# Cross-attention's values with the turned probabilities as weights, in full fp32

**Trace summary.** How to read it: one execution, slowest core, us unless ns; L and a number is a source line. 1 busy time by engine, 2 the same in 40 slices (tenths; PEclk the granted TensorE clock), 3 DMA queues, 4 the chain that set the end, 5 groups by cost and what they waited for, 6 DMA issues and landing times.

```text
span 2550.9 us, 37884 instructions
## 1 busy us (share of the span) xinstructions
PE 2472.0 (97%) x13656; PEld 2123.4 (83%) x13656; DVE 1713.0 (67%) x3539; ACT 1532.6 (60%) x3277; POOL 572.4 (22%) x480
## 2 busy tenths in 40 slices
PE   8999999999999999999999999999999999978897
PEld 6888888888888888888888888888888888866786
DVE  4566666666777765556877766566777777776665
ACT  5655555655666665555666665556665656556563
POOL 3201110221112131211111231311212111363452
PEclk9999999999999999999999999999999999989899
DMA  8344444452422345334323345235232343511143
GB/s 314 103 163 159 142 144 159 140 177 100 134 98 81 104 139 185 110 117 133 96 84 104 122 133 190 100 105 175 96 103 81 120 129 126 173 54 58 59 149 99
DMA packets 168984, 322.42 MB, mean 126 GB/s; under 512 B 20320, under 2 KB 78432, under 8 KB 166240
## 3 DMA queue, kind: packets, MB, share of 16 engines
q1 hardware_dynamic: 168800, 320.00, 38.0%
HBM read 250.74 MB, written 69.21 MB: 125 GB/s over the span
## 4 chain that ended last, share of the span: by engine, by line
PE 83%; ACT 7%; DVE 6%; POOL 2%; issue 1%; DMA 0%; SPq 0%; DVEq 0%; POOLq 0%
PE ps L723 23%; PE ps L596 10%; PE ps L737 9%; PE ps L810 6%; PE ps L580 5%; PE ps L613 5%; PE ps L697 3%; PE ps L667 3%; PE ps L665 3%; PE ps L668 3%; PE ps L666 3%; PE ps L664 3%; PE ps L687 2%; PE ps L757 2%; ACT prob L934 1%; ACT r_turn L913 1%
## 5 line engine op out<-in xcount | busy, mean ns | idle before, releaser
L723 PE MATMUL ps<-wvo,outT 128*128 128x512 f32 x3072 | 744.9, 396 | 7.3 <-DVE cq L1295 3.3
L723 PEld LDWEIGHTS ps<-wvo,outT 128*128 128x128 f32 x3072 | 566.0, 188 | 136.2 <-issue 13.7
L934 ACT ACTIVATE prob<-ps,nmax 128x512 f32<-128x512 f32 (+3 forms) x512 | 268.0, 526 | 337.6 <-DVE nmax L1240 331.7
L1315 DVE TENSOR_TENSOR y<-ps,y 128x512 f32<-128x512 f32 x512 | 329.9, 680 | 65.2 <-PE ps L723 61.9
L1615 POOL TENSOR_TENSOR r_turn<-r_turn,sin 128x512 f32<-128x512 f32 x64 | 82.8, 1293 | 991.9 <-ACT r_turn L913 991.9
L596 PE MATMUL ps<-cq,wabs 128*128 128x512 f32 x1152 | 298.6, 403 | 0.3 <-DVE cq L1295 0.3
L941 ACT ACTIVATE prob<-prob,rinv 128x512 f32<-128x512 f32 (+3 forms) x512 | 246.2, 552 | 59.7 <-DVE rinv L1492 59.7
L737 PEld LDWEIGHTS ps<-pT,kv 128*128 128x128 f32 x1536 | 245.4, 188 | 35.5 <-DVE y L1315 4.8
L737 PE MATMUL ps<-pT,kv 128*128 128x512 f32 (+3 forms) x1536 | 262.2, 320 | 7.5 <-DVE y L1315 4.1
L1240 DVE TENSOR_REDUCE nmax<-ps 128x1 f32<-128x512 f32 (+3 forms) x512 | 251.6, 491 | 17.5
L596 PEld LDWEIGHTS ps<-cq,wabs 128*128 128x128 f32 x1152 | 208.1, 189 | 39.9 <-issue 0.6
(11 more groups left out here) (172 smaller groups left out, 4539.2 us busy)
## 6 DMA issues: line engine op xcount, KB each, us to landing
wvo<-keep_o SPq DMA_DIRECT2D x192, 512.0 KB, 5.3
wabs<-keep_q SPq DMA_DIRECT2D x288, 192.0 KB, 2.5
keep_o<-wvo SPq DMA_DIRECT2D x64, 512.0 KB, 5.3
wv_raw<-wvp SPq DMA_DIRECT2D x16, 1152.0 KB, 6.9
keep_q<-wabs SPq DMA_DIRECT2D x96, 192.0 KB, 2.8
pw_raw<-wdm SPq DMA_DIRECT2D x30, 512.0 KB, 3.8
wq_raw<-wqp SPq DMA_DIRECT2D x32, 256.0 KB, 2.6
y<-x SPq DMA_DIRECT2D x4, 2048.0 KB, 10.5
```

The source lines that it names most:

```text
L723: last = nc.tensor.matmul(dst, outT[oi][:, p % 2, hh, P * i:P * i + P], wvo[wi][:, hh, SEQ * g:SEQ * g + SEQ], start=(hh == 0 and c == 0), ...
L934: nc.scalar.activation(prob[:, PCOL[i]:PCOL[i] + P * (i + 1)], ps[:, bk, c0:c0 + P * (i + 1)], ACT.Exp, bias=nmax[:, i:i + 1], accum_out=r ...
L1315: nc.vector.tensor_tensor(dst, full(name), dst, ALU.add).then_inc(drained[bank_of(name)], 1)
```

**Starting point.**

| what | value |
|---|---|
| median of 3 runs | 2549.3 us (2548.05 to 2551.91) |
| profiled execution, time / span | 2552.69 us / 2550.9 us |
| granted clock, mean | 0.989 |
| TensorE matmul / VectorE / ScalarE busy | 2472.0 (97%) / 1713.0 / 1532.6 us |
| chain that ended last, share of TensorE | 83% |
| values `xv` (L775), 192 matmuls, busy | 53.1 us |
| turning back `xo` (L784), 256 matmuls, busy | 22.8 us |
| VectorE low halves of `xpT` (L1205), 64, busy | 41.2 us, 685 ns each |
| ScalarE copies to `avT` (L1071), 64, busy | 35.9 us, 585 ns each |
| ScalarE high halves of `xpT` (L1075), 64, busy | 34.5 us, 594 ns each |

**Computes.**

```python
def _L0_xattn_ref(q, k, v, start_pos, mask):       # q: x (4,512,1024); k = v: ctx (4,64,256)
    xq = q.reshape(b, s, N_KV_HEADS, N_REP, HEAD_DIM)
    xk = k.reshape(b, t, N_KV_HEADS, HEAD_DIM)
    xv = v.reshape(b, t, N_KV_HEADS, HEAD_DIM)
    scores = jnp.einsum('bsgrd,btgd->bgrst', xq, xk) / math.sqrt(HEAD_DIM)
    scores = scores + mask
    probs = jax.nn.softmax(scores.astype(jnp.float32), axis=-1).astype(q.dtype)
    out = jnp.einsum('bgrst,btgd->bsgrd', probs, xv)
    return out.reshape(b, s, N_HEADS * HEAD_DIM)
...
x = _layernorm(x + _L0_attn_ref(x, ...), axis=-1)
x = _layernorm(x + _L0_xattn_ref(x, ctx_1024, ctx_1024, 0, mask_SxS2_ff0), axis=-1)
x = _layernorm(x + _L0_ffn_ref(x, ...), axis=-1)
```

**Change tried.** The turned probabilities, 128x128 a block, become the weights, and the 66 columns of the context block move. Both are full fp32 and are not split, so the low halves of probabilities and context go. The result has rows on partitions, so the stage `xo` and the copy to `avT` go, and VectorE divides straight from the bank of `xv`. The new `xv` stands at the head of the step after `xp`, where `xo` stood; the residual, statistics, norm and store of a unit come one step earlier.

```diff
-X_STAGES = ("xT", "xs", "xp", "xv", "xo")
+X_STAGES = ("xT", "xs", "xp", "xv")
...
-    for stage in ("xo", 0, 1, "turns", "xs", 2, 3, "ti", "xT", "xv", "xp"):
+    for stage in ("xv", 0, 1, "turns", "xs", 2, 3, "ti", "xT", "xp"):
...
-        xpT = [[sb(f"xpT{k}{i}", [P, SB, P], F32R) for i in range(2)] for k in range(2)]
...
+        xpT = [sb(f"xpT{k}", [P, SB, P], F32) for k in range(2)]
+        vb = sb("vb", [P, GROUPS // 2, VCOL], F32)
...
                 def cross_values(c, u):
-                    pe.wait_ge(vb_lo, c + 1)
+
+                    pe.wait_ge(vb_set, 3 * c + 3)
+                    pe.wait_ge(vb_ld, 32 * (c + 1))
                     for k in range(2):
                         settled(("xp", c, u, k))
                         dst = claim(("xv", c, u, k))
-                        for q, (pi, vi) in enumerate(PASSES):
-                            last = nc.tensor.matmul(dst[:VCOL, :], vb[vi][:, 2 * (u // SB) + k, :], xpT[k][pi][:],
-                                                    start=(q == 0), stop=(q == 2))
-                        last.then_inc(filled, 1)
-
-                def turn_cross_values(c, u):
-                    for k in range(2):
-                        settled(("xv", c, u, k))
-                        dst = claim(("xo", c, u, k))
                         for r in range(REP):
-                            last = nc.tensor.transpose(dst[:, VCOL * r:VCOL * r + VCOL], avT[:, k, P * r:P * r + P],
-                                                       ident[:VCOL, :VCOL])
+                            last = nc.tensor.matmul(dst[:, VCOL * r:VCOL * r + VCOL], xpT[k][:, r, :], vb[:, 2 * (u // SB) + k, :],
+                                                    start=True, stop=True)
                         last.then_inc(filled, 1)
...
-                    cross("xo", turn_cross_values)
+                    cross("xv", cross_values)
                     if out:
                         outputs(n - 2, (0, 1))
...
                     cross("xT", turn_rows)
-                    cross("xv", cross_values)
                     ffn(OUTER, down)
                     cross("xp", turn_cross_probs)
...
-                    u = unit_at(l, "xv")
-                    if u is not None:
-                        for k in range(2):
-                            name = ("xv", c, u, k)
-                            nc.scalar.copy(avT[:, k, :], full(name)[:VCOL, :]).then_inc(drained[bank_of(name)], 1)
                     u = unit_at(l, "xp")
                     if u is not None:
                         for k in range(2):
-                            nc.scalar.copy(xpT[k][0][:], full(("xp", c, u, k)).rearrange("p (r s) -> p r s", r=REP)).then_inc(xp_hi, 1)
+                            name = ("xp", c, u, k)
+                            nc.scalar.copy(xpT[k][:], full(name).rearrange("p (r s) -> p r s", r=REP)).then_inc(drained[bank_of(name)], 1)
...
-                    u = unit_at(l, "xp")
-                    if u is not None:
-                        for k in range(2):
-                            name = ("xp", c, u, k)
-                            dve.wait_ge(xp_hi, 2 * (UNITS * c + u) + k + 1)
-                            lo(xpT[k][1][:], ring_ap(name).rearrange("p (r s) -> p r s", r=REP), xpT[k][0][:], drained[bank_of(name)])
```

More of the change, by code:

```diff
@@ L65 @@
 UNIT_STEP = [3 + 3 * u // 2 for u in range(UNITS)]
-X_STAGES = ("xT", "xs", "xp", "xv", "xo")
-X_END = UNIT_STEP[-1] + 8
+X_STAGES = ("xT", "xs", "xp", "xv")
+X_END = UNIT_STEP[-1] + 7
 KEY_STEP = (2, UNIT_STEP[SB])
@@ L274, in decoder_program @@
         side = place["at"]
-        xpT = [[sb(f"xpT{k}{i}", [P, SB, P], F32R) for i in range(2)] for k in range(2)]
-        avT_at = place["at"]
-        avT = sb("avT", [VCOL, 2, SEQ], F32)
-        vb_raw = sb("vb_raw", [P, GROUPS // 2, VCOL], F32, at=avT_at)
+        xpT = [sb(f"xpT{k}", [P, SB, P], F32) for k in range(2)]
+        vb = sb("vb", [P, GROUPS // 2, VCOL], F32)
         av = sb("av", [P, SEQ], F32)
-        vb = [sb(f"vb{i}", [P, GROUPS // 2, VCOL], F32R) for i in range(2)]
-        side_end = place["at"]
+        side_end = place["at"] = max(place["at"], side + 4 * (2 * (QL + KVL) + KQ * P + 2 * (KVL + DM)))
         lg_at = place["at"]
@@ L363, in decoder_program @@
         kc_ld, vb_ld, mk_ld = sem("kc_ld"), sem("vb_ld"), sem("mk_ld")
-        x_const, kb_zero, kb_hi, kb_lo, vb_set, vb_hi, vb_lo = (sem(s) for s in (
-            "x_const", "kb_zero", "kb_hi", "kb_lo", "vb_set", "vb_hi", "vb_lo"))
+        x_const, kb_zero, kb_hi, kb_lo, vb_set = (sem(s) for s in ("x_const", "kb_zero", "kb_hi", "kb_lo", "vb_set"))
         x1_stat, x1_mean, x1_var, x1_root, x1_done = (sem(s) for s in ("x1_stat", "x1_mean", "x1_var", "x1_root", "x1_done"))
         x2_stat, x2_mean, x2_var, x2_root, x2_done = (sem(s) for s in ("x2_stat", "x2_mean", "x2_var", "x2_root", "x2_done"))
-        xT_hi, xp_hi, xmax, xsub, xexp, xinv, xres = (sem(s) for s in (
-            "xT_hi", "xp_hi", "xmax", "xsub", "xexp", "xinv", "xres"))
+        xT_hi, xmax, xsub, xexp, xinv, xres = (sem(s) for s in ("xT_hi", "xmax", "xsub", "xexp", "xinv", "xres"))
         x2_st = sem("x2_st")
@@ L511, in step @@
                             for k in range(2):
-                                sp.dma_start(vb_raw[CTX * k:CTX * k + CTX, :, XD * k:XD * k + XD],
+                                sp.dma_start(vb[CTX * k:CTX * k + CTX, :, XD * k:XD * k + XD],
                                              ctx_in[c].rearrange("t (q k d) -> k t q d", k=2, d=XD)[k]).then_inc(vb_ld, 16)
-                        u = unit_at(l, 7)
+                        u = unit_at(l, 6)
                         if u is not None and u >= SB:
@@ L1051, in cross_early @@
                                              scale=rstd1[:]).then_inc(x1_done, 1)
-                    u = unit_at(l, 6)
+                    u = unit_at(l, 5)
                     if u is not None and u >= SB:
@@ L1170, in step @@
                             cross_keys_high(c, KEY_STEP.index(l))
-                        if l == 2:
-                            act.wait_ge(vb_ld, 32 * (c + 1))
-                            nc.scalar.copy(vb[0][:], vb_raw[:]).then_inc(vb_hi, 1)
                     if 0 <= m < N and m % 2 == 0:
@@ L1328, in cross_sums @@
                 def cross_sums(c, l):
-                    u = unit_at(l, "xo")
+                    u = unit_at(l, "xv")
                     if u is not None:
@@ L1334, in cross_sums @@
                             dve.wait_ge(xres, t)
-                        turned = [full(("xo", c, u, k))[:, 0:REP * VCOL].rearrange("p (r c) -> p r c", c=VCOL) for k in range(2)]
+                        turned = [full(("xv", c, u, k))[:, 0:REP * VCOL].rearrange("p (r c) -> p r c", c=VCOL) for k in range(2)]
                         sums = [rs[:, 2 * REP * k:2 * REP * k + 2 * REP].rearrange("p (r k) -> p r k", k=2) for k in range(2)]
@@ L1339, in cross_sums @@
                         for k in range(2):
-                            name = ("xo", c, u, k)
+                            name = ("xv", c, u, k)
                             dve.wait_ge(xinv, 2 * t + k + 1)
@@ L1402, in cross_late @@
                         stats(y[:, c % 2, u, :], st1, mv1, nm1, ve1, x1_stat, x1_mean, x1_var, t)
-                    u = unit_at(l, 5)
+                    u = unit_at(l, 4)
                     if u is not None and u >= SB:
@@ L1575, in cross @@
                         else:
-                            pool.wait_ge(filled, USE["xo", c - 1, UNITS - 1, 1] + 1)
+                            pool.wait_ge(filled, USE["xv", c - 1, UNITS - 1, 1] + 1)
                         if b < BATCHES:
                             pool.wait_ge(filled, USE["pj", b, 1, M_ORDER[-1]] + 1)
-                        nc.gpsimd.memset(vb_raw[:], 0.0).then_inc(vb_set, 1)
+                        nc.gpsimd.memset(vb[:], 0.0).then_inc(vb_set, 1)
                         for i in range(2):
@@ L1584, in cross @@
                         for k in range(2):
-                            nc.gpsimd.memset(vb_raw[CTX * k:CTX * k + CTX, :, 2 * XD + k:2 * XD + k + 1], 1.0).then_inc(vb_set, 1)
+                            nc.gpsimd.memset(vb[CTX * k:CTX * k + CTX, :, 2 * XD + k:2 * XD + k + 1], 1.0).then_inc(vb_set, 1)
                         pool.wait_ge(vb_set, 3 * c + 3)
[L1587 to L1590, removed]
+                    u = unit_at(l, 3)
                     if u is not None:
@@ L1593, in cross @@
                         for k in range(2):
-                            settled(("xo", c, u, k))
+                            settled(("xv", c, u, k))
                         nc.gpsimd.tensor_tensor(y[:, c % 2, i, c0:c0 + SEQ], y[:, c % 2, i, c0:c0 + SEQ], av[:],
```

**Effect.** Faster: a run takes 1.2% less time than it did.

The kernel after takes 2518.72 us (median of 4; 2517.23 to 2519.64) against 2549.78 before: a ratio of 0.9878, interval 0.9864 to 0.9893, 31 us saved. The profiled execution has a span of 2517.9 us, 33.0 less than before.

What follows compares the result with a forecast made beforehand. TensorE was taken to bound the kernel wherever the change acts. Slots (1 to 4 us), bank waits (2) and the last batch (1) made about 5 us off 2549.3, so 2544.5 us, between 2533 and 2556.

Steps and rivals of the forecast that it cites:

- TensorE's shorter slots for the new product: Cross-attention units: 16 instructions in 1.85 to 1.92 us against 1.96, returning 1 to 4 us over 32 units.
- shorter bank waits in the first three batches: First three batches: less VectorE and ScalarE work shortens small bank waits, for an estimated 2 us.
- the last batch's units: Cross-attention among feed-forward tiles: 1.37 us less VectorE work a unit nearly cancels against a new wait, 1 us gained.
- The new wait for ScalarE's copy: Last batch: new products directly follow the turning of the probabilities and wait for ScalarE's copy of 0.59 us.
- The strongest case for slower: Last eight units: ScalarE's late copy costs 1.5 to 2 us each, lower clock follows; plus 14 us, 2558; slower 0.19.

**Why the prediction was wrong.**

The prediction said faster, 2544.5 us between 2533 and 2556; it is 2518.72 against 2549.78 before, 31 us less. The direction was right. Three terms made up its 5 us: TensorE's shorter slots for the new product, 1 to 4; shorter bank waits in the first three batches, 2; and the last batch's units, 1.

**What VectorE's freed queue is worth: the term that failed.** The last batch's cross-attention, eight units, runs among feed-forward tiles. The prediction saw that TensorE there waits in part for VectorE, but set VectorE's part at 1.37 us of work a unit, against a new wait of TensorE for ScalarE's copy of the turned probabilities, and took the two as nearly cancelling, with 1 us gained. The stretch that holds these units shrank from 192.0 to 168.5 us, 23.5 us.

The main cause, and of the whole outcome, is that VectorE's low halves of the turned probabilities are gone (the subtractions that the split product needed). Left out of the kernel before, with TensorE's work kept, they save 21.1 us of the 31 (2530.53 against 2551.61 us), 19.8 of them in that stretch; put back whole into the kernel after, which then took 2535.95 us, they cost 15.8 there. What was missed is where they stood. VectorE waited there 20.8 us in 7 waits for probabilities that TensorE turns last in a step, and the rest of its step and the next stood behind, with `av`, the divided result whose bank TensorE's next scores need. In the kernel before with the low halves only moved behind that work, the stretch took 176.3 us: 15.7 us came back with no work removed. The prediction counted the busy time that VectorE would lose, where it had to read what VectorE waited for and what waited behind it.

The Trainium skill's page "PSUM — Partial Sum Buffer", section "Engine vs sequencer instructions", says that VectorE's queue is strictly first in, first out. The trace agrees: the feed-forward's maxima, which need nothing of the probabilities, start at 2303.13 us, right behind the low halves, which had waited 2.03 us; without the low halves they follow the preceding subtraction (of the turned rows) at once.

How the stretch's gain splits into wait and work is only bounded. When VectorE in the kernel after only waited where the low halves had stood, the stretch grew by 8.8 us (the kernel took 2528.77 us); when it did two subtractions of the same size there and waited for nothing, by 6.4 (2527.63 us), but that work was twice held up by GpSimd, which the true low halves were not.

**The clock was priced only on the other side.** The prediction had lower clock follow a new wait, but not higher clock follow where waits go. In this stretch the granted clock went from 0.89 to 0.96, and about 9.4 of the 23.5 us are TensorE's busy time that shrank with it, beside 12.6 us of idle time. With the low halves alone left out, and TensorE's work as before, busy time shrank by 8.0 us at a clock of 0.94. One place shows how: behind a wait of 4.43 us in the kernel before, the clock was at 0.50 and the products ran 0.43 us apart instead of 0.23 for some 4 us.

**The new wait for ScalarE's copy** is real and small: 6.1 us in 8 waits, the longest 2.5. The strongest case for slower, 1.5 to 2 us in every unit and 14 us in all, did not come.

**TensorE's slots: direction right, size low.** The prediction had 0.04 to 0.11 us a unit, 1 to 4 us in all, from a pace of 0.115 an instruction. The pace is 0.110, a unit takes 1.76 us where it took 1.95 on average, and the 24 units among heads alone give 4.6 us. The pace hardly depends on the columns, as was expected: six instructions of 128 columns had taken 0.72 us, 0.120 each. The prediction put that down to the load of the 128x128 weights. The Trainium skill's page "TensorE: Matmul & The Clock Gate", section "LDWEIGHTS (loading the stationary operand)", gives a load's time as its columns over 1.2, in ns, whatever the rows, which is 107 ns for 128 columns. The measured pace of 110 ns is close to it, but the eight turnings back of the kernel before, whose loads have 128 columns of 66 rows, took 0.49 us, 61 ns each, which is faster than the page's rule allows. So the columns are shown not to set the pace; that the weight load sets it is likely and not shown.

**Bank waits among heads:** 2 us were expected, and TensorE's idle time there fell from 14.3 to 10.8 us, 3.5. With the low halves put back into the kernel after, this stretch stayed at 1565.5 us (1565.1 without them), so it is not VectorE's freed work that gave them. Of the 3.5 us, 2.4 are six waits of TensorE for the bank of the turned rows, which are gone in the kernel after.

What stays open: the kernel before without the low halves is still 3.8 us longer in the stretch among tiles than the kernel after. The shorter slots are about 1.5 of that; between the missing copies, the two bank claims, the earlier end of a unit and the spread between executions no run decides.

**What to carry to other kernels.**

Before calling an engine's freed work worthless because the engine is not the bottleneck, read what it waits for and what stands behind that wait in its own queue. An instruction that waits for another engine's last result of a step, placed ahead of work that is ready, makes the bottleneck engine wait later, and the wait is paid again in clock: here the low halves cost TensorE 11.8 us of idle time and 8.0 us of slower work. Moving it back in the queue can cure one stage and ruin another whose buffers it drains: among feed-forward tiles the move saved 15.7 us, among heads it cost 95.

**What the runs showed of the hardware beyond that.**

VectorE's subtraction of two SBUF operands of 128x512 has a median of 684 ns, but can be held up by GpSimd. Timeline of the kernel after with two such subtractions a unit added, which serve nothing (`idle`), and GpSimd's logits (`lg`):

```profile
2312.95 2.99 DVE L1343 TENSOR_TENSOR idle<-idle 128x512 f32<-128x512 f32 x2
2325.07 1.28 DVE L1343 TENSOR_TENSOR idle<-idle 128x512 f32<-128x512 f32 x2
...
2313.11 2.28 POOL L1583 TENSOR_TENSOR lg<-lg,mx 128x1024 f32<-128x1024 f32 x1 [5.05 <-DVE mx L1364]
```

The pair took 2.99 us beside GpSimd's instruction and 1.28 where none ran, and a single one up to 2391 ns. Every one of the 13 pairs that ran beside a GpSimd instruction was longer, 1.78 us at least. The same subtraction with one operand in PSUM, the low half of before, never took over 693 ns in 64, though 13 of its pairs ran beside a GpSimd instruction too. The Trainium skill's page "Trainium Architecture — The Big Picture", section "What this means for kernel authors", says that VectorE and GpSimd share a port pair under an exclusive lock. The runs agree that the two get in each other's way, with 0.5 to 1.7 us lost at a time.
